# A threshold that takes ScalarE's scaled positive part off instead of a mask, with row sums, softplus and product chunks in a new order

### What does this kernel compute?

```python
sim = jnp.einsum('bhnd,bhmd->bnm', Q, K) / (jnp.sqrt(jnp.float32(d)) * H)   # (4, 512, 512)
k = max(1, int(n * 0.3))                                                    # 153
threshold = jax.lax.top_k(sim, k)[0][:, :, -1:]
A = jax.nn.sigmoid(sim) * (sim >= threshold)
A = (A + jnp.swapaxes(A, -1, -2)) * 0.5
x = x + (1.0 - gamma) * layernorm(x) + gamma * A                            # (4, 512, 512)
xt = layernorm(x)
logits = xt @ gate_w.T                                                      # 16 experts, top 2
scores = jnp.sqrt(jax.nn.softplus(logits))
# gather up to 256 tokens of each expert, gated FFN (inner size 352), weighted sum,
# and a shared FFN of the same size for all tokens; both are added to x
```

### What was edited?

At the end of a group's search VectorE now writes -2^100 times the upper end of the bracket. For each tile ScalarE writes relu(2^100 * sim - 2^100 * upper end), which is 0 up to the upper end and huge above it, and VectorE subtracts that from the similarity before it takes the eight largest. VectorE's mask pass is gone, and ScalarE has one more pass for each of the 16 tiles. Four buffers hold these parts, in the place of the old mask and of the two old results. The orders of the calls on TensorE, ScalarE, VectorE and GpSimd are changed too.

```diff
+LIFT = 2.0 ** 100
...
+            def lift(g, tiles):
+                act.wait_ge(high_ready, g + 1)
+                if g == 0 and tiles[0] >= NT:
+                    act.wait_ge(threshold_done, 1)
+                for q in tiles:
+                    if Q * g + q >= len(lifted_sb):
+                        act.wait_ge(rest_read, Q * g + q - len(lifted_sb) + 1)
+                    nc.scalar.activation(lifted_sb[q % len(lifted_sb)], sim[GROUP * g + q // NT][:, q % NT, :], ACT.Relu,
+                                         scale=LIFT, bias=minus_high[:, q:q + 1]).then_inc(lifted_ready, 1)
...
# search, last step (VectorE)
                 if k == SEARCH_STEPS - 1:
+                    nc.vector.tensor_scalar(minus_high[:, :], bracket[:, 1, 0, :], -LIFT, None,
+                                            ALU.mult).then_inc(high_ready, 1)
                     return
...
# threshold (VectorE)
-                def higher(q):
-                    return mark(nc.vector.tensor_scalar(above[:, q % NT, :], tile_of(g, q), high_t[:, q:q + 1], None,
-                                                        ALU.is_gt))
-
                 def lowered(q):
-                    return mark(nc.vector.scalar_tensor_tensor(out=below[q % 2][:, :], in0=above[:, q % NT, :],
-                                                               scalar=-BIG, in1=tile_of(g, q),
-                                                               op0=ALU.mult, op1=ALU.add))
+                    dve.wait_ge(lifted_ready, Q * g + q + 1)
+                    rest = lifted_sb[q % len(lifted_sb)]
+                    return mark(nc.vector.tensor_tensor(rest, tile_of(g, q), rest, ALU.subtract))
...
# order on ScalarE, first group
             shared_high(0)
+            left_kept(2)
+            count(0, 0)
+            left_kept(3)
+            count(0, 1)
             shared_high(1)
-            count(0, 0)
-            left_kept(2)
-            count(0, 1)
-            left_kept(3)
-            similarity_kept(2, (0,))
-            count(0, 2)
             act.wait_ge(pads_ready, 1)
             shared_high(2)
+            count(0, 2)
+            similarity_kept(2, (0,))
             count(0, 3)
+            row_sums(0, 0)
+            lift(0, range(NT))
             similarity_kept(2, (1, 2, 3))
-            row_sums(0, 0)
+            sigmoids(0)
             row_sums(0, 1)
-            sigmoids(0)
             similarity_kept(3)
+            lift(0, range(NT, Q))
             sigmoids(1)
             row_sums(1, 0)
             normed(0, 0)
...
# order on ScalarE, second group
             count(1, 3)
+            sigmoids(2)
+            lift(1, range(NT))
             hidden_values(2, 0)
...
+            lift(1, (NT, NT + 1))
             hidden_values(2, 2)
+            lift(1, (NT + 2, NT + 3))
+            hidden_values(3, 0)
             hidden_high(2, 2)
-            sigmoids(2)
-            hidden_values(3, 0)
-            sigmoids(3)
-            result(2)
             row_sums(2, 0)
             row_sums(2, 1)
+            sigmoids(3)
+            hidden_values(3, 1)
             logits_kept(1)
-            hidden_values(3, 1)
+            act.wait_ge(xn_stored, 32)
+            softplus_part(slice(0, Q))
             row_sums(3, 0)
             row_sums(3, 1)
-
-            act.wait_ge(xn_stored, 32)
-            softplus_part(slice(0, Q))
+            hidden_high(3, 0)
+            result(2)
+            normed(2, 0)
             roots(0, slice(0, Q))
...
# order on TensorE
             turn_adjacency(0)
-            batch_rows(0, (0, 1))
+            batch_rows(0, (0,))
+            batch_rows(0, (1,))
+            batch_rows(0, (2,))
+            batch_rows(0, (3,))
             pe.wait_ge(shared_split, 2)
-            gate_up(0, 0, range(1))
-            batch_rows(0, (2, 3))
-            gate_up(0, 0, range(1, MI))
+            gate_up(0, 0, (0,))
+            gate_up(0, 0, (1,))
+            gate_up(0, 0, (2,))
             turn_adjacency(1)
-            gate_up(1, 1, range(1))
+            gate_up(1, 1, (0,))
             pe.wait_ge(shared_split, 3)
-            down(0, 1)
-            gate_up(1, 1, range(1, MI))
+            down(0, 1, (0,))
+            gate_up(1, 1, (1,))
+            down(0, 1, (1,))
+            down(0, 1, (2,))
+            gate_up(1, 1, (2,))
...
# order on VectorE, second group
             residual(1, 0)
+            start(1)
             residual(1, 1)
-            start(1)
             search(1, 0)
```

More of the change, by code:

```diff
@@ L53, in up @@
         return self.value
+PE_ORDER = (("turned",), ("fold",), ("left", 0), ("left", 1), ("sim", 0), ("sim", 1), ("left", 2), ("left", 3),
[3 rows of a table added]
+            ("gate", 2), ("xT", 3, 1), ("xT", 3, 2), ("xT", 3, 3), ("logit", 2), ("gate", 3), ("place", 0),
+            ("logit", 3), ("table",), ("place", 1), ("spare",))
 def bank_turns(batches):
     order = []
[L60 to L64, removed]
-        else:
-            order.extend((f"t{j % 2}", names + (j,)) for j in range(4))
-    order.extend([("s", ("logit", 0)), ("s", ("logit", 1)), ("s", ("gate", 2)), ("s", ("logit", 2)),
-                  ("t0", ("gate", 3)), ("t0", ("logit", 3)), ("s", ("place", 0)), ("s", ("place", 1)), ("s", ("spare",)), ("t1", ("table",))])
+    for kind, *at in PE_ORDER:
+        if kind in ("sim", "adjT"):
+            order.extend((f"t{j % 2}", (kind, at[0], j)) for j in range(4))
+        elif kind == "xT":
+            order.extend((f"t{j % 2}", (kind, at[0], j)) for j in at[1:])
+        else:
+            bank = {("left", 0): "t0", ("left", 1): "t1", ("left", 2): "t0", ("left", 3): "t1", ("gate", 3): "t0",
+                    ("logit", 3): "t0", ("table",): "t1"}.get((kind, *at), "s")
+            order.append((bank, (kind, *at)))
     seen, turns = {}, {}
@@ L176, in build @@
         below = [sb(f"below{r}", [P, N]) for r in range(2)]
+        lifted_sb = [below[r][:, :] for r in range(2)]
+        above_wide = nc.alloc_sbuf_tensor_at("above_wide", [P, 2, N], F32, offset=above_base)
+        lifted_sb.extend(above_wide[:, r, :] for r in range(2))
         probe = sb("probe", [P, 2, Q])
@@ L206, in build @@
         std_s = sb("std_s", [P, Q])
+        minus_high = std_s
         norm_mul = [sb(f"norm_mul{r}", [P, NT]) for r in range(GROUP)]
@@ L281, in build @@
         probe_ready, signs_ready = sem("probe_ready"), sem("signs_ready")
+        high_ready, lifted_ready, rest_read = sem("high_ready"), sem("lifted_ready"), sem("rest_read")
+        threshold_done = sem("threshold_done")
         x_stats = sem("x_stats")
@@ L577, in expert_gate_up, with down @@
                     last.then_inc(gu_ready, 1)
-            def down(n, s):
-                for m in range(MI):
+            def down(n, s, chunks=range(MI)):
+                for m in chunks:
                     pe.wait_ge(h_split, MI * n + m + 1)
@@ L648, in _ @@
             pe.wait_ge(shared_split, 3)
-            down(0, 1)
-            gate_up(1, 1, range(1, MI))
-            turn_logits(0)
[L652 to L658, removed]
+            down(0, 1, (0,))
[3 more added lines that the diff above has]
+            gate_up(1, 1, (2,))
@@ L659, in _ @@
+            batch_rows(1, (0,))
+            turn_logits(0)
+            batch_rows(1, (1,))
+            down(1, 1, (0,))
+            down(1, 1, (1,))
+            down(1, 1, (2,))
+            gate_up(2, 0, (0,))
+            batch_rows(1, (2,))
+            gate_up(2, 0, (1,))
+            gate_up(2, 0, (2,))
+            batch_rows(1, (3,))
+            gate_up(3, 1, (0,))
+            down(2, 1, (0,))
+            gate_up(3, 1, (1,))
+            down(2, 1, (1,))
             turn_logits(1)
-            gate_up(3, 1, range(1, 2))
@@ L661, in _ @@
             turn_adjacency(2)
+            down(2, 1, (2,))
+            gate_up(3, 1, (2,))
             turn_adjacency(3)
[L663 to L668, removed]
+            batch_rows(2, (0,))
+            batch_rows(2, (1,))
+            down(3, 1, (0,))
+            down(3, 1, (1,))
+            down(3, 1, (2,))
+            batch_rows(2, (2,))
@@ L669, in _ @@
+            batch_rows(2, (3,))
+            gate_up(4, 2, (0,))
+            batch_rows(3, (0,))
             gate(2)
-            batch_rows(3, (2, 3))
+            batch_rows(3, (1,))
+            batch_rows(3, (2,))
+            gate_up(4, 2, (1,))
+            batch_rows(3, (3,))
             turn_logits(2)
-            gate_up(4, 2, range(1, 2))
             gate(3)
             places(0)
-            gate_up(4, 2, range(2, MI))
+            gate_up(4, 2, (2,))
+            down(4, 1, (0,))
@@ L676, in _ @@
             turn_logits(3)
-            gate_up(5, 3, range(1))
-            down(4, 1)
+            gate_up(5, 3, (0,))
+            gate_up(5, 3, (1,))
+            down(4, 1, (1,))
+            down(4, 1, (2,))
             slot_table(0)
             slot_table(1)
-            gate_up(5, 3, range(1, MI))
-            gate_up(6, 0, range(1))
```

(190 more changed lines are left out.)

4 lines of the change are left out of this document (removed), and 3 rows, old and new, of the table PE_ORDER.

### What did one profiled run look like?

The page is one execution under the profiler, slowest core; times in us unless marked ns, Lnnn a source line. Parts: engine busy times, 40 slices in busy tenths (PEclk is TensorE's granted clock), DMA queues, the critical chain, the costliest instruction groups (busy, mean ns, idle before and its releaser), DMA issues.

```text
span 451.7 us, 7773 instructions
## 1 busy us (share of the span) xinstructions
PE 394.1 (87%) x2612; PEld 337.7 (75%) x2612; DVE 302.3 (67%) x727; ACT 294.2 (65%) x567; POOL 192.7 (43%) x197
## 2 busy tenths in 40 slices
PE   4754277997964799999999999999999999999991
PEld 2211047896952479999989999999999999999990
DVE  0399777998994694697425776767766766767630
ACT  3687886375699356454347777777787777777731
POOL 2144112633504641323572655545566555454322
PEclk9955685996995699999999999999999999999997
DMA  5280075061300376021396889889988989889533
GB/s 189 69 321 0 1 284 188 3 201 33 48 0 3 52 273 141 1 35 17 58 313 150 225 245 272 254 243 262 274 217 244 262 239 269 254 238 277 113 48 46
DMA packets 28811, 71.87 MB, mean 159 GB/s; under 512 B 3344, under 2 KB 3600, under 8 KB 28784
## 3 DMA queue, kind: packets, MB, share of 16 engines
q1 hardware_dynamic: 19440, 50.58, 33.7%
q0 software_dynamic: 9344, 20.98, 23.0%
HBM read 50.57 MB, written 20.97 MB: 158 GB/s over the span
## 4 chain that ended last, share of the span: by engine, by line
PE 71%; ACT 11%; DVE 7%; POOL 4%; issue 3%; DMA 1%; POOLq 0%; ACTq 0%; SPq 0%; DVEq 0%
PE gu_bank L475 12%; PE gu_bank L477 11%; PE gu_bank L476 11%; PE y_bank L475 7%; PE y_bank L477 7%; PE y_bank L476 7%; PE bank_t L464 4%; ACT signs L826 4%; PE bank_t L448 3%; ACT signs L837 2%; PE gu_bank L572 2%; PE bank_t L528 2%; DVE x_sb L1311 1%; PE bank_t L456 1%; DVE bn L1304 1%
## 5 line engine op out<-in xcount | busy, mean ns | idle before, releaser
L475 PE MATMUL gu_bank<-xT_hi,w_hi 128*128 128x256 f32 (+2 forms) x512 | 144.1, 281 | 2.6 <-DVE xT_lo L1422 2.6
L477 PE MATMUL gu_bank<-xT_hi,w_lo 128*128 128x256 f32 (+2 forms) x512 | 142.9, 279 | 0.0
L476 PE MATMUL gu_bank<-xT_lo,w_hi 128*128 128x256 f32 (+2 forms) x512 | 142.8, 279 | 0.0
L1655 POOL DMA_INDIRECT out<-y_sb,slot_token x32 | 68.6, 2143 | 86.3 <-ACT y_sb L1036 81.5
L475 PEld LDWEIGHTS gu_bank<-xT_hi,w_hi 128*128 128x128 f32 (+2 forms) x512 | 95.6, 187 | 3.8 <-issue 3.0
L1436 DVE TENSOR_TENSOR w_lo<-w_raw,w_hi 128x1408 fp32r<-128x1408 f32 (+1 forms) x64 | 76.6, 1217 | 29.7 <-ACT w_hi L801 29.7
L476 PEld LDWEIGHTS gu_bank<-xT_lo,w_hi 128*128 128x128 f32 (+2 forms) x512 | 95.7, 187 | 0.9
L477 PEld LDWEIGHTS gu_bank<-xT_hi,w_lo 128*128 128x128 f32 (+2 forms) x512 | 95.7, 187 | 0.0
L801 ACT ACTIVATE w_hi<-w_raw 128x1408 fp32r<-128x1408 f32 (+4 forms) x80 | 70.7, 922 | 1.3 <-DMA w_raw<-in_W2T 0.9
L475 PE MATMUL y_bank<-w_hi,hidden_hi 96*128 96x512 f32 (+1 forms) x144 | 59.8, 415 | 2.3 <-POOL hidden_lo L1617 2.3
L477 PE MATMUL y_bank<-w_hi,hidden_lo 96*128 96x512 f32 (+1 forms) x144 | 57.8, 401 | 0.0
(11 more groups left out here) (194 smaller groups left out, 682.4 us busy)
## 6 DMA issues: line engine op xcount, KB each, us to landing
w_raw<-in_W1T SPq DMA_DIRECT2D x16, 704.0 KB, 6.4
w_raw<-in_W3T SPq DMA_DIRECT2D x16, 704.0 KB, 6.9
w_raw<-in_W2T SPq DMA_DIRECT2D x16, 512.0 KB, 4.0
x_sb<-in_x SPq DMA_DIRECT2D x4, 1024.0 KB, 9.4
out<-x_sb SPq DMA_DIRECT2D x4, 1024.0 KB, 4.3
xn_rows<-xn SPq DMA_DIRECT2D x4, 1024.0 KB, 4.4
out<-y_sb POOLq DMA_DIRECT2D x8, 512.0 KB, 5.9
w_raw<-in_W2T SPq DMA_DIRECT2D x16, 192.0 KB, 4.2
```

What stands on the lines that cost most here:

```text
L475: nc.tensor.matmul(dst, w[0], v[0], start=first, stop=False)
L476: nc.tensor.matmul(dst, w[0], v[1], start=False, stop=False)
L477: return nc.tensor.matmul(dst, w[1], v[0], start=False, stop=last)
L1655: nc.gpsimd.indirect_dma_start(out=out_rows[:, :], out_offset=bass.IndirectOffsetOnAxis(ap=slot_token[:, at:at + 1], axis=0), in_=y_sb[e % ...
```

### How fast was the old version?

| quantity | value |
|---|---|
| time, median of 3 runs | 452.98 us (451.89 to 453.52) |
| the profiled execution: time, span | 453.4 us, 451.7 us |
| busy over the span: TensorE, VectorE, ScalarE, GpSimd | 394.1, 302.3, 294.2, 192.7 us |
| 41 to 55 us (14 us): TensorE, VectorE, ScalarE busy | 5.82, 11.07, 11.92 us |
| 55 to 75 us (20 us): the same | 15.02, 16.79, 14.93 us |
| 75 to 122 us (47 us): the same | 44.67, 40.93, 25.92 us |
| 122 to 150 us (28 us): the same | 15.19, 19.61, 25.30 us |
| 150 to 224 us (74 us): the same | 73.48, 51.35, 35.48 us |
| 224 to 440 us (216 us): the same | 216.00, 141.48, 151.99 us |
| TensorE's wait for the masked sigmoids of the third batch | 9.5 us |
| its next waits, for VectorE's residual rows | 3.6 us |

### What was predicted before the run?

The prediction took TensorE, busy from about 150 us, as the bound, its start set by a ScalarE and VectorE chain. 8.2 us gained less 5.7 us lost, about 2.5 us, plus slightly shorter TensorE waits: 450.0 us, range 444.5 to 455.5.

### Did it help?

The kernel now needs 1.4% more time.

| kernel | median | runs |
|---|---|---|
| before | 452.67 us | 8 runs, 451.58 to 453.53 |
| changed | 458.62 us | 8 runs, 455.41 to 461.4 |

The changed kernel takes 1.014 times as long, interval 1.0118 to 1.0162: about 6 us slower. Its runs spread over 6 us, those of the kernel before over 2. The execution behind the profile took 461.4 us, one of the longest, with a span of 459.7 us, so its trace shows some 2 us more than the medians differ by.

A forecast was written before the change was run, and what follows sets the result against it.

The forecast's parts named there:

- The early cost of 5.7 us: First group, ScalarE: eight new passes (5.6 us) ahead of the first normed rows delay the chain; 5.7 us in the sum.
- the second search was to come some 6 us later: After the first group: the first shared products start some 6 us later, and the second search with them.
- The gain of 8.2 us in the second group: Second group, VectorE: mask passes gone from the chain plus the new order around the softplus, together up to 8.2 us.
- 3.5 us of masks off VectorE's chain: Second group: its half of the 7.0 us of VectorE mask passes lies on the chain, 3.5 us gained.
- 4.66 us of waiting for the softplus: VectorE idles 4.66 us before adding the third batch's residual rows; softplus ahead of the fourth batch's row sums gains this.
- In the second group the passes fit into ScalarE's waits.: Second group, ScalarE: the new passes, about 0.7 us a tile, fit into its waits.
- TensorE is busy throughout, so the change can only move the moment at which that stretch begins: From about 150 us TensorE is busy throughout; only its start can move, about 2.5 us earlier residual rows.
- The way to the other side that the prediction named, 455.5 us,: Early delay of 6 us or more goes through whole, softplus stays late, only 3.5 us of masks return; slower: 0.25.

### Why was the prediction wrong?

**The main cause.** The change moves work to the engine that was already setting the pace. Each tile gives VectorE back about 0.4 us (a mask of 0.48 us goes, the subtract is slightly dearer than the multiply and add) and costs ScalarE a pass of 0.71 us, the positive part. In the first group ScalarE leads the chain, and the eight passes stand ahead of the first normed rows. With the masks put back in that group alone the kernel took 453.1 us instead of 458.6, against 452.3 before: 5.5 of the 6 us lost are back, and TensorE's wait for the first group's normed rows, 2.4 us before and 6.2 in the changed kernel, is 2.6. With eight passes of the same size whose results nobody reads, the kernel before rose by 3.5 us, and the kernel with masks in the first group alone by 4.1 (3.7 against the kernel before of each set of runs); TensorE's wait for the normed rows rose with them, from 2.4 to 4.7 us and from 2.6 to 6.5. So ScalarE's time itself, not the data it hands over, makes most of the loss.

The Trainium skill, "ScalarE: Activation LUTs", section "What ACT_TABLE_LOAD costs", gives 280 ns and 0.833 ns an element for an activation whose bias is a pointer, which is an estimate of 706 ns for 512 elements; the trace's 710 to 713 ns agree.

**The early cost of 5.7 us: right in size.** The eight passes were to push the first normed rows and the fourth batch's similarity back. The trace has 65.81 to 70.85 us and 53.83 to 56.43 (2.6 us, where 3.5 was forecast), and removing the passes gave 5.5 us of time. The way was not all as forecast: the second search was to come some 6 us later, and ended only 1.8 us later than before (117.41 to 119.22 us); with the masks back in the first group it ended at 115.97 us, so 3.2 us go that way. Of the 6.5 us between the profiled executions of these two kernels another 2.5 come behind TensorE's start on the third batch's masked sigmoids: up to the experts' gathers the same 578 matmuls were busy for 78.78 us at a granted clock of 0.94 in the changed kernel, and for 76.30 us at 0.98 with those masks back.

**The gain of 8.2 us in the second group: the step that failed.** It was the sum of 3.5 us of masks off VectorE's chain and 4.66 us of waiting for the softplus. It came out at about nothing: with all the new orders and the positive parts in the second group alone, so without the early cost, the kernel took 453.1 us against 452.3 of the kernel before beside it. Two things went wrong in it.

- *"In the second group the passes fit into ScalarE's waits."* ScalarE had few: it was busy for 25.30 of 28 us between 122 and 150 us, in the very table the prediction was made from. With the positive parts of both groups put into the old orders, VectorE was level with the kernel before at the masked sigmoids (137.98 against 138.11 us), though the normed rows had come 5.3 us late, and then stood for 10.21 us instead of 4.66 waiting for ScalarE's softplus. The masks' time came off VectorE and was handed back at its next wait for ScalarE; that kernel took 459.0 us, 6.6 more than before, where eight unread passes in the first group alone cost 3.5. So in the old orders the rest of the exchange lost some 3 us instead of gaining 3.5.
- *The softplus wait was counted as free time.* ScalarE was at work all through it, and TensorE's own waits behind it were 3.6 us, not 4.66. The new order did end that wait, but it also put the third batch's sigmoids and four of the new passes ahead of the high parts of the normed rows: VectorE waited 7.36 us for those within the second threshold, which took 21.5 us instead of 17.1. Taking that wait out by another order on ScalarE and VectorE gave 459.2 us, no gain: VectorE then waited 3.71 us for the fourth batch's sigmoids and TensorE 6.0 us for up values, both of ScalarE. The new orders alone, with masks everywhere, took 455.4 us, 3 us more than before. Positive parts in the second group of that kernel took the time from 455.4 to 453.1 us, but it is not shown that the 2.2 us are the masks': in the traces a gap before the masked sigmoids that waits for nothing is 2.5 us shorter in the faster kernel (3.50 us against 6.02). No run moved the softplus by itself.

**"TensorE is busy throughout, so the change can only move the moment at which that stretch begins": it held in substance.** From 41 us to the first slot tokens TensorE worked 152.27 us before and 151.43 after, at the same granted clock of 0.86, and the stretch grew from 181.1 to 188.6 us. All of the loss is TensorE waiting. But the residual rows, by which the prediction measured that moment, slipped by only 3.5 us (148.37 to 151.87), while the end of the profiled execution slipped by 8.0. TensorE's start on the third batch's masked sigmoids slipped by 7.9 us (140.90 to 148.84), but that is no general mark either: with masks back in the first group it slipped by 4.1 us and the end by 1.5.

**The way to the other side that the prediction named, 455.5 us,** had the right mechanism, the early delay with too little coming back, and was 3.1 us too low since it still credited 3.5 us of masks. It got a chance of 0.25 because the gain was summed from VectorE's idle time without asking what ScalarE was doing in it.

**What stays open.** Why the new orders with masks everywhere cost 3 us was not isolated. Two things in that kernel's trace stand out: VectorE waits 2.66 and 1.21 us for the high parts, and the gap before its masked sigmoids is 6.02 us, against 3.52 before, for which the trace names no cause. In that gap the DMA engines were busy for 0.59 of the time, in the same gap of the other seven traces for 0.01; whether the one makes the other was not tested. Nor do the parts add up: the positive parts in the old orders cost 6.6 us, the new orders without them 3, both together 6. The last 1.4 us between the unread passes and the changed kernel were not isolated. The changed kernel's runs, which spread over 6 us, go with the clock: the three longest, 461.1 to 461.4 us, had a mean granted clock of 0.917, the shortest, 455.4 us, 0.931. What sets the clock of a run stays open.

### What carries over to other kernels?

Before work is moved from one engine to another, compare their busy shares in the stretch that sets the time, not over the span: here the receiving engine was at 25.3 of 28 us, and 0.4 us off VectorE was bought with 0.7 us of ScalarE. The shares aren't enough: in the first group, where most of the loss arose, ScalarE was busy for 26.85 and VectorE for 27.86 of the 34 us from 41 to 75, and only the place of the new passes ahead of the first normed rows told which of the two the chain ran through. Before a wait is counted as time to be gained, see what the engine waited for did in it: here it was busy throughout, and in both orders that were run the wait came back at another consumer (7.36 us, then 3.71 and 6.0). To price such a pass by itself, add the same pass with an unread result to the old kernel.

### What did the runs show of the hardware?

The masked sigmoids, eight VectorE passes that read two tiles of SBUF, took 5.39 us in the kernel before and with masks back in both groups, but 6.92 us in the changed kernel and 7.04 with masks in the first group alone. What GpSimd did beside them in the changed kernel (start, length, line, tile):

```profile
144.38 1.29 POOL L1697 DMA_DIRECT2D out<-y_sb  x1 [0.31 <-POOL base_mul L1653]
145.24 2.33 POOL L1676 TENSOR_TENSOR hidden<-silu_g,up_u 96x256 f32<-96x256 f32 x2
```

In the kernel before, GpSimd's products of that shape began at 149.45 us, after the passes had ended, and took 1.86 us. So both sides are slower together: the passes by 1.5 us, the two products by 0.5. In the kernel with VectorE's wait taken out the contrast lies within one run: the four passes at 140.86 us took 2.74 us, the four at 147.32, with GpSimd's products from 147.04 on, 4.13; the products took 1.87 us there, so only the passes were slower. The Trainium skill, "SBUF — State Buffer", section "SBUF: two separate sides", says that a VectorE operation with two SBUF inputs and a GpSimd operation that reads SBUF share a pair of ports which one holds for its whole instruction while the other blocks; the direction agrees, and no run here shows the lock itself. What these 1.5 us do to the end was not isolated.
